# Blur by two full diagonal blocks and two 64x64 corner blocks on opposite array tiles, those of f first, then those of q

**Profile.** How to read it: one execution, slowest core, us unless ns; L and a number is a source line. 1 busy time by engine, 2 the same in 40 slices (tenths; PEclk the granted TensorE clock), 3 DMA queues, 4 the chain that set the end, 5 groups by cost and what they waited for, 6 DMA issues and landing times. The chain is left out here.

```text
span 6719.3 us, 86528 instructions
## 1 busy us (share of the span) xinstructions
PE 5994.8 (89%) x30184; PEld 3250.1 (48%) x30184; DVE 3701.8 (55%) x6989; ACT 2731.7 (41%) x4163; POOL 1417.2 (21%) x1615
## 2 busy tenths in 40 slices
PE   5899999999999999999995999999999999998000
PEld 1455555555555555555552555555555555554000
DVE  8333333334333333333333888888888888886333
ACT  8111111111111111111113777777777777774677
POOL 0211111111111111111111333333333333331000
PEclk6999999999999999999997999999999999999555
DMA  0111111111111111111112323232323232321899
GB/s 2 51 69 65 58 58 58 57 73 61 58 58 57 60 73 58 58 57 58 64 64 95 106 103 114 101 113 103 112 101 113 103 111 101 113 99 70 366 425 408
DMA packets 117742, 683.92 MB, mean 102 GB/s; under 512 B 30728, under 2 KB 35080, under 8 KB 35336
## 3 DMA queue, kind: packets, MB, share of 16 engines
q1 hardware_dynamic: 117392, 679.48, 27.1%
HBM read 340.74 MB, written 338.69 MB: 101 GB/s over the span
## 5 line engine op out<-in xcount | busy, mean ns | idle before, releaser
L519 PE MATMUL p_tt<-tt_hi,p_xT_hi 128*128 128x512 f16 x4096 | 1552.5, 379 | 21.2 <-issue 20.0
L519 PE MATMUL p_tt<-tt_lo,p_xT_hi 128*128 128x512 f16 x4096 | 1552.4, 379 | 0.0
L519 PE MATMUL p_tt<-tt_hi,p_xT_lo 128*128 128x512 f16 x4096 | 1552.4, 379 | 0.0
L602 DVE SCALAR_TENSOR_TENSOR p_x<-p_tt,p_x 128x512 f32<-128x512 f32 x256 | 177.1, 692 | 1746.4 <-PE p_tt L519 1746.4
L846 PE MATMUL p_f<-p_mask,p_blur 128*128 128x512 f32 x2048 | 966.3, 594 | 1.0 <-ACT p_fsq L940 1.0
L852 PE MATMUL p_q<-p_sq,p_blur 128*128 128x512 f32 x2048 | 962.4, 592 | 1.6 <-ACT p_sq L956 1.6
L560 ACT ACTIVATE p_xT_hi<-p_tr 128x512 f16<-128x512 f32 x256 | 132.6, 602 | 1992.1 <-PE p_tr L509 1992.1
L519 PEld LDWEIGHTS p_tt<-tt_hi,p_xT_hi 128*128 128x128 f16 x4096 | 400.9, 98 | 493.0 <-issue 24.0
L519 PEld LDWEIGHTS p_tt<-tt_hi,p_xT_lo 128*128 128x128 f16 x4096 | 400.8, 98 | 483.2
L519 PEld LDWEIGHTS p_tt<-tt_lo,p_xT_hi 128*128 128x128 f16 x4096 | 400.8, 98 | 469.7
L852 PEld LDWEIGHTS p_q<-p_sq,p_blur 128*128 128x128 f32 x2048 | 389.0, 190 | 491.8 <-issue 472.6
(11 more groups left out here) (123 smaller groups left out, 9204.4 us busy)
## 6 DMA issues: line engine op xcount, KB each, us to landing
x_rows<-p_x SPq DMA_DIRECT2D x128, 1024.0 KB, 5.3
y_rows<-p_y SPq DMA_DIRECT2D x128, 1024.0 KB, 3.9
p_y<-y_rows SPq DMA_DIRECT2D x128, 1024.0 KB, 7.0
p_x<-x_rows SPq DMA_DIRECT2D x128, 1024.0 KB, 7.3
p_x<-in_x_dram SPq DMA_DIRECT2D x64, 1024.0 KB, 6.8
out_dram<-p_relu SPq DMA_DIRECT2D x64, 1024.0 KB, 9.1
y_stats<-p_y_st SPq DMA_DIRECT2D x128, 24.0 KB, 1.5
p_bias<-in_L_conv_bias_dram SPq DMA_DIRECT2D x1, 1024.0 KB, 4.6
```

The lines of the kernel that those rows point to most:

```text
L519: last = nc.tensor.matmul(tt_ps[n % 2][:], a[:, k, :], group(b[:, k, :], n), start=(k == 0 and i == 0), stop=(k == BLOCKS - 1 and i == 2))
L602: dve.scalar_tensor_tensor(group(x1[:], g), tt_ps[g % 2][:], 1.0 / TT_SCALE, group(xs[:, t.place(2)], g), ALU.mult, ALU.add).then_inc(x1_d ...
```

**Timings so far.**

| what | value |
|---|---|
| median of 3 runs | 6724.09 us (6722.78 to 6724.12) |
| the profiled execution's own time | 6721.14 us |
| its span in the trace | 6719.3 us |
| TensorE (PE) busy in the span | 5994.8 us, 89% |
| VectorE (DVE) | 3701.8 us, 55% |
| ScalarE (ACT) | 2731.7 us, 41% |
| GpSimd (POOL) | 1417.2 us, 21% |
| f matmuls (L846), 2048 records | 966.3 us, mean 594 ns |
| q matmuls (L852), 2048 records | 962.4 us, mean 592 ns |

**Computes.**

```python
    def _L2_conv_ref(x):
        ...                                     # kern: 7x7 Gaussian, sigma 1.5
        def blur(m):
            return jax.lax.conv_general_dilated(m, kern, window_strides=(1, 1), padding=[(PAD, PAD), (PAD, PAD)], dimension_numbers=('NCHW', 'OIHW', 'NCHW'), feature_group_count=C)
        mask = jnp.clip(x, 0.0, 1.0)
        for _ in range(NUM_ITERS):
            filtered = blur(mask)
            local_mean_sq = blur(mask * mask)
            local_var = jnp.maximum(local_mean_sq - filtered * filtered, 0.0)
            edge_weight = jnp.exp(-local_var * 10.0)
            mask = edge_weight * filtered + (1.0 - edge_weight) * mask
        return (mask > THRESHOLD).astype(x.dtype)
...
    x = x + _L0_conv_ref(_gn(x), ...)
    x = x + _L1_conv_ref(_gn(x), ...)
    x = x + _L2_conv_ref(_gn(x))
    x = x + _L3_conv_ref(_gn(x), ...)
```

**Modification.** A unit's four full matmuls become, for a pair at once, two full matmuls with the diagonal blocks and two 64x64 matmuls with the corners, which stand on opposite tiles of the array (rows 0 to 63 with columns 64 to 127, and the reverse). All of f is issued first, then all of q. The full matmul starts the bank and the corner adds to half of its partitions. On ScalarE and VectorE the work is put in another order: normalisation of the next tile comes after the weights, output copies and a square; `differences` is split into `change` (which reads f) and `variance` (which reads q), both output halves of each following one another; the first unit of the next tile is no longer begun at the end of the slot. GpSimd does its root before both additions. The cut parts replace two calls of `unit` by one of `blur_pair`.

```diff
--- before
+++ after
@@ -823,11 +823,10 @@
                     root(t - 1, 1)
                 if cur:
                     update(t, 1)
-                if exists(g, tiles):
-                    add_relu(g, 0)
                 if far:
                     root(f, 0)
                 if exists(g, tiles):
+                    add_relu(g, 0)
                     add_relu(g, 1).then_inc(x2_done, 1)
 
...
@@ -836,22 +835,29 @@
         def _(pe):
             pe.wait_ge(blur_in, 16)
 
-            def unit(t, it, cg, o):
-                u = 4 * it + 2 * cg + o
-
-                need(pe, fsq_done, t.times(8, u - 1))
-                need(pe, diff_done, t.times(8, u - 1))
+            def blur_pair(t, it, cg):
+
+                u = 4 * it + 2 * cg
+                top, low = slice(0, P // 2), slice(P // 2, P)
+                m = [flat(part(mask, t.place(2), cg, h)) for h in range(2)]
+                s = [flat(part(sq, it, cg, h)) for h in range(2)]
                 pe.wait_ge(mask_done if it else mask_in, t.times(4, 2 * cg + 2))
-                for h in range(2):
-                    last = nc.tensor.matmul(f_ps[o][:], blur[:, h, P * o:P * o + P], flat(part(mask, t.place(2), cg, h)),
-                                            start=(h == 0), stop=(h == 1))
-                last.then_inc(f_done, 1)
-                need(pe, var_done, t.times(8, u - 1))
+                for o in range(2):
+                    need(pe, fsq_done, t.times(8, u + o - 1))
+                    need(pe, diff_done, t.times(8, u + o - 1))
+                    nc.tensor.matmul(f_ps[o][:], blur[:, o, P * o:P * o + P], m[o], start=True, stop=False, skip_group_check=True)
+                nc.tensor.matmul(f_ps[0][low], blur[top, 1, P // 2:P], m[1][top], start=False, stop=True,
+                                 tile_position=(0, P // 2), skip_group_check=True).then_inc(f_done, 1)
+                nc.tensor.matmul(f_ps[1][top], blur[low, 0, P:P + P // 2], m[0][low], start=False, stop=True,
+                                 tile_position=(P // 2, 0), skip_group_check=True).then_inc(f_done, 1)
                 pe.wait_ge(sq_done[it], t.times(2, cg + 1))
-                for h in range(2):
-                    last = nc.tensor.matmul(q_ps[o][:], blur[:, h, P * o:P * o + P], flat(part(sq, it, cg, h)),
-                                            start=(h == 0), stop=(h == 1))
-                last.then_inc(q_done, 1)
+                for o in range(2):
+                    need(pe, var_done, t.times(8, u + o - 1))
+                    nc.tensor.matmul(q_ps[o][:], blur[:, o, P * o:P * o + P], s[o], start=True, stop=False, skip_group_check=True)
+                nc.tensor.matmul(q_ps[0][low], blur[top, 1, P // 2:P], s[1][top], start=False, stop=True,
+                                 tile_position=(0, P // 2), skip_group_check=True).then_inc(q_done, 1)
+                nc.tensor.matmul(q_ps[1][top], blur[low, 0, P:P + P // 2], s[0][low], start=False, stop=True,
+                                 tile_position=(P // 2, 0), skip_group_check=True).then_inc(q_done, 1)
 
             def conv(t, n):
...
@@ -874,8 +880,7 @@
             def slot(t):
                 cur, nxt, prv, old = (exists(t + k, tiles) for k in (0, 1, -1, -2))
                 if cur:
-                    unit(t, 0, 0, 0)
-                    unit(t, 0, 0, 1)
+                    blur_pair(t, 0, 0)
                 if old:
                     conv(t, 0)
                     conv(t, 1)
...
@@ -979,65 +981,64 @@
                 if cur:
                     fsquare(t, 0, 0, 0)
                     fsquare(t, 0, 0, 1)
-                if nxt:
-                    need(act, tr_mask, t.times(4, 4))
-                    normalise(t + 1, 0, xhat[:], xs[:, (t + 1).place(4)], xhat_done)
-                if cur:
                     weigh(t, 0, 0, 0)
+                    weigh(t, 0, 0, 1)
                 if old:
                     need(act, y3_stored, t.times(16, -32))
                     need(act, y3_stats, t.times(1, -2))
                     copy_y3(t - 2, 0)
-                if old:
                     copy_y3(t - 2, 1)
                 if cur:
-                    weigh(t, 0, 0, 1)
+                    square(t, 1, 0)
+                if nxt:
+                    need(act, tr_mask, t.times(4, 4))
+                    normalise(t + 1, 0, xhat[:], xs[:, (t + 1).place(4)], xhat_done)
+                if cur:
                     fsquare(t, 0, 1, 0)
+                    fsquare(t, 0, 1, 1)
                 if far:
                     act.wait_ge(y_in[f.place(2)], loaded(f, 2))
                     need(act, x2_done, f.times(1))
                     relu_y1(f, 0)
                     relu_y1(f, 1)
                 if cur:
-                    square(t, 1, 0)
-                    fsquare(t, 0, 1, 1)
                     weigh(t, 0, 1, 0)
-                if far:
-                    for c in range(2, C - 1):
-                        relu_y1(f, c)
-                if cur:
                     weigh(t, 0, 1, 1)
                 if far:
-                    relu_y1(f, C - 1).then_inc(relu_done, 1)
+                    for c in range(2, 5):
+                        relu_y1(f, c)
+                if cur:
+                    fsquare(t, 1, 0, 0)
+                    fsquare(t, 1, 0, 1)
+                if far:
+                    relu_y1(f, 5)
+                    relu_y1(f, 6)
+                    relu_y1(f, 7).then_inc(relu_done, 1)
                 if prv:
                     need(act, tr_x3, t.times(4, -4))
                     normalise(t - 1, 1, x3hat[:], x3[:], x3hat_done)
                 if cur:
-                    fsquare(t, 1, 0, 0)
+                    weigh(t, 1, 0, 0)
+                    weigh(t, 1, 0, 1)
+                    square(t, 1, 1)
                 if old:
                     copy_y3(t - 2, 2)
                     copy_y3(t - 2, 3)
-                if cur:
-                    square(t, 1, 1)
-                    fsquare(t, 1, 0, 1)
                 if nxt:
                     square(t + 1, 0, 0)
-                if cur:
-                    fsquare(t, 1, 1, 0)
-                    weigh(t, 1, 0, 0)
-                    weigh(t, 1, 0, 1)
                 if prv:
                     for j in range(4):
                         act.wait_ge(tr_x3, t.times(4, j - 3))
                         act.activation(x3T_hi[:, 4 * j:4 * j + 4, :], ps[j][:].rearrange("p (k b) -> p k b", k=4),
                                        ACT.Copy).then_inc(x3_hi_done, 1)
                 if cur:
+                    fsquare(t, 1, 1, 0)
                     fsquare(t, 1, 1, 1)
+                if nxt:
+                    square(t + 1, 0, 1)
+                if cur:
                     weigh(t, 1, 1, 0)
-                if cur:
                     weigh(t, 1, 1, 1)
-                if nxt:
-                    square(t + 1, 0, 1)
 
             slots(act, slot, -3, 3, tiles - 5, tiles + 1)
 
@@ -1051,7 +1052,7 @@
                     last = dve.bn_aggr(mv[i][:, g, :], st[i][:, g, :])
                 last.then_inc(moments[i], 1)
 
-            def differences(t, it, cg, o):
+            def change(t, it, cg, o):
                 u = 4 * it + 2 * cg + o
                 m = flat(part(mask, t.place(2), cg, o))
                 dve.wait_ge(fsq_done, t.times(8, u + 1))
...
@@ -1060,7 +1061,11 @@
                 else:
                     need(dve, mask_done, t.times(4, u - 3))
                     dve.scalar_tensor_tensor(step[:, u, :], f_ps[o][:], 1.0, m, ALU.mult, ALU.subtract).then_inc(diff_done, 1)
+
+            def variance(t, it, cg, o):
+                u = 4 * it + 2 * cg + o
                 dve.wait_ge(q_done, t.times(8, u + 1))
+                dve.wait_ge(fsq_done, t.times(8, u + 1))
                 need(dve, weight_done, t.times(8, u - 3))
                 dve.scalar_tensor_tensor(var[:, u % 4, :], q_ps[o][:], 1.0, fsq[:, u % 4, :], ALU.mult, ALU.subtract).then_inc(var_done, 1)
 
@@ -1090,7 +1095,10 @@
                 cur, nxt, prv, far, old = (exists(t + k, tiles) for k in (0, 1, -1, 2, -2))
                 f = t + 2
                 if cur:
-                    differences(t, 0, 0, 1)
+                    change(t, 0, 0, 0)
+                    change(t, 0, 0, 1)
+                    variance(t, 0, 0, 0)
+                    variance(t, 0, 0, 1)
                     weighted(t, 0, 0, 0)
                     weighted(t, 0, 0, 1)
                 if prv:
@@ -1099,50 +1107,52 @@
                         dve.wait_ge(tr_over, t.times(2, j - 1))
                         dve.tensor_tensor(x3[:, 1024 * j:1024 * j + 1024], rows_ps[j],
                                           xs[:, (t - 1).place(4), 1024 * j:1024 * j + 1024], ALU.add).then_inc(x3_done, 1)
-                if cur:
-                    differences(t, 0, 1, 0)
-                if prv:
                     dve.wait_ge(x3_done, t.times(2))
                     norm_stats(t - 1, 1, x3[:])
                 if cur:
```

(77 more changed lines are left out.)

**Effect.** Change in run time: +0.17%.

The changed kernel takes 6735.6 us (median of 20 runs, 6729.29 to 6740.61) against 6724.47 us before (20 runs, 6721.76 to 6726.51): a ratio of 1.0017, 95% interval 1.001 to 1.0024. It is slower by 0.17 us a tile. The profiled execution has a span of 6733.2 us.

A forecast was written before the change was run, and what follows sets the result against it. The prediction took TensorE to bound the second pass: 3.4 us a tile saved by overlapping corners, less 1.3 us for switches, leaves 2.1 us, over 64 tiles 134 us, giving 6590 us, range 6430 to 6790.

The forecast's parts named there:

- the one way to slower that was worked out: TensorE, second pass: corners run one behind the other and every switch pays its tail, 166 us more, 6890 us; slower had 0.32.
- TensorE bounds the second pass before the change: Second pass: TensorE busy all 400 us of the stretch, 39.5 us a tile; VectorE the next floor at about 32.2 us.
- the four records of the two corners would take the time of three records: TensorE's blur of a pair: second corner's first record beside first corner's second, 0.43 us saved, 3.4 us a tile.
- half of the 16 switches a tile: TensorE, full to half tiles and back: tails of 0.16 us laid bare cost 2.6 us a tile; half taken, 1.3 us.
- Whole overlap with every tail paid: TensorE, second pass: corners wholly side by side, all switches paying their tail, saves 4.3 us a tile: 6449 us.
- TensorE may now wait too: Second pass: reordered ScalarE and VectorE work puts normalisation behind the first weights, so TensorE might wait; no size given.

**Why the prediction was wrong.**

Predicted were 6590 us (6430 to 6790), most likely faster; measured were 6735.6 us, 0.17% slower than before. The time lies in the range and on the other side, and that it lies in the range is luck: the one way to slower that was worked out gave 6890 us, outside the range, and did not happen.

The main cause: in the changed kernel GpSimd's two additions (5.15 us a tile) run at the moment when VectorE multiplies two steps by their weights, and those multiplications take 4.17 us instead of 1.28. VectorE has no slack from there to the read of an f bank for which TensorE waits, so TensorE idles 2.35 us a tile; behind 23 of 40 such waits it then ran at 1.2 GHz for a while, which costs another 0.94 us a tile. Letting the same additions begin after VectorE's next threshold, with all work kept, gave 6541.48 us (ratio to before 0.9729, interval 0.971 to 0.9749); cutting them from 1024 to 8 columns each gave 6533.41 us. So the collision costs 194 to 202 us, 3.0 to 3.2 us a tile, which turns a kernel 2.7% faster than before into one 0.17% slower.

Point by point:

- That TensorE bounds the second pass before the change, at 39.5 us a tile, was right: it was busy for the whole of the stretch read.
- That the four records of the two corners would take the time of three records of 0.43 us, as they go out in order, was wrong: both records of one corner start 0.01 us after those of the other, so they take the time of two.
- A matmul record outlives the start of the next by 0.16 us, and half of the 16 switches a tile between full and half array were to lay this tail bare. That was wrong in the count: each switch costs about 0.15 us. The Trainium skill (TensorEngine Tiling (Array Packing), Key Properties) says that tiles work independently and that a change of mode drains the engine; the trace agrees with both, with 0.01 us and 0.15 us. The two errors go opposite ways: TensorE's work fell by 4.3 us a tile, where the prediction took 2.1. Whole overlap with every tail paid, 4.3 us and 6449 us, stood beside the sum and was not chosen.
- The step that failed is the one that gave a price of zero to the new order: "TensorE may now wait too" was said, with an eye to ScalarE and VectorE, and no term was made of it. Waits and the lower clock took back 4.5 us a tile (4.3 + 0.17): 2.35 before f, 0.94 by the lower clock behind it, 0.94 for ScalarE's copies of the convolution (1.0 with the additions made small); some 0.2 are not traced. The diff showed the cause in two places: GpSimd's root moved ahead of both additions, and ScalarE's last relu, which they need, moved behind squares of the second iteration. What was missing was to ask what VectorE would be doing when they run.
- The forecast of slower, by corners one behind the other at 6890 us, named the wrong mechanism. The corners ran side by side and made TensorE's work shorter.
- The order could not simply have been left as it was: with the array part alone in the old order the kernel took 6934.37 us, with 5.8 us of waits for f banks a tile. With the new order and full blocks it took 6778.68 us: there a smaller stall of VectorE and longer work of TensorE leave 0.3 us of wait for f a tile.

What stays open: whether GpSimd's order alone or ScalarE's later relu puts the additions there was not tried apart. In one tile of the changed kernel, the last relu ended at 4629.82, the root's last operation began at 4631.50 and the additions at 4631.66, so the root was the last to hold them; right behind the relu, two additions of 2.36 us would have run to about 4634.5 (an estimate), still beside the multiplication that began at 4633.19. The wait for ScalarE's copies, about 1 us a tile, was not taken away either.

**What to carry to other kernels.**

When the engine that bounds a stage gets faster, price the others' chains in the new order, GpSimd's included: an engine that is busy a third of the time (GpSimd here, 139 of 400 us) can stall another by when it runs. Look for the operation whose mean duration has grown without a change of its own (here 685 to 1056 ns), find in the timelines of the other engines what runs beside exactly those instances, and try moving that by one wait before judging the change.

**What the runs showed of the hardware.**

An addition on GpSimd with two operands in SBUF and a multiplication on VectorE with two operands in SBUF take turns, whole instructions at a time: the ends 4634.03, 4634.58, 4636.81 and 4637.37 us alternate, and a multiplication of 0.69 us lasted 2.86. The Trainium skill (SBUF — State Buffer, SBUF: two separate sides) calls the port pair that VectorE and GpSimd share an exclusive lock: a GpSimd operation, or a VectorE operation with two SBUF inputs against one of GpSimd that reads SBUF, holds it for the whole instruction if it starts first. The trace agrees, with those four times. Beside the same additions, eight statistics of VectorE with one SBUF operand took 2.71 us against 2.70, and its pairs of subtractions with one operand in PSUM 1.27 and 1.28 us against 1.27: they were not slowed.

Two float32 matmuls on opposite 64x64 tiles interleave by record, 0.01 us apart, and a switch between full array and tiles costs about 0.15 us either way. One wait of TensorE of 2.28 us was followed by a mean granted clock of 0.58 over 3.3 us, where the four records right behind it took 1.37 us more than at 2.4 GHz, over half of the wait once more; a wait of 2.42 us in a later tile was followed by none of this. Of 40 such waits, 23 were followed by a stretch at 1.2 GHz. The waits for ScalarE's copies, of up to 1.2 us, 44 in 1600 us with the additions moved, were not: the granted clock stayed at 1.00 there.
